# Attention rounds reordered, and the first norm's statistics of chunks 12 to 31 on ScalarE

**Trace summary.** One profiled execution on the slowest core, in us unless ns is written; L12 is line 12 of the kernel. 1 busy time (PEld: TensorE's weight loads), 2 busy tenths in 40 slices (PEclk: granted clock), 3 DMA queues, 4 the chain that ended last, 5 costly groups with the idle time before them and its releaser, 6 DMA issues.

```text
span 966.3 us, 15148 instructions; the slowest of 8 cores (958.5 to 966.3 us)
## 1 busy us (share of the span) xinstructions
PE 763.1 (79%) x4674; PEld 376.2 (39%) x4674; DVE 540.1 (56%) x1401; ACT 371.3 (38%) x720; POOL 88.3 (9%) x142
## 2 busy tenths in 40 slices
PE   1742688989988999898245667679979999999995
PEld 0621243444454445444122223234434444444442
DVE  2347667888888887777667888888440011100010
ACT  1312243554555555544455455456403310033000
POOL 6101000010000000000111011102301001100001
PEclk9998888999999999999657999989999999999998
DMA  9999990269999990002401254446496002110022
GB/s 174 167 206 221 213 182 27 89 176 110 110 110 110 111 125 8 1 1 32 90 33 66 99 185 168 162 173 218 176 293 239 1 1 44 24 20 1 10 34 44
DMA packets 32976, 102.78 MB, mean 106 GB/s; under 512 B 5377, under 2 KB 6657, under 8 KB 32386
## 3 DMA queue, kind: packets, MB, share of 16 engines
q0 software_dynamic: 17728, 58.99, 37.5%
q1 hardware_dynamic: 14978, 42.80, 12.1%
q10 hardware_dynamic: 192, 0.02, 0.0%
HBM read 108.34 MB, written 46.14 MB: 160 GB/s over the span
## 4 chain that ended last, share of the span: by engine, by line
PE 54%; DVE 19%; issue 15%; DMA 5%; ACT 3%; DVEq 1%; POOL 1%; another core or an unknown queue 1%; ACTq 0%; POOLq 0%
PE pX L1187 6%; PE pX L1320 6%; PE pCR L1320 6%; PE pCR L1187 5%; DMA WVb<-WV 5%; PE pVA L1145 4%; PE pVB L1147 4%; PE pCA L1335 3%; PE pVA L1335 3%; PE pCB L1336 3%; PE pVB L1336 3%; DVE cvt L941 2%; DVE p1s L634 1%; DVE h2x L965 1%; PE pCA L1179 1%
## 5 line engine op out<-in xcount | busy, mean ns | idle before, releaser
L1145 PE MATMUL pVA<-WVb,hT 128*128 128x512 bf16 x256 | 98.6, 385 | 0.3 <-DVE big L949 0.3
L1147 PE MATMUL pVB<-WVb,hT 128*128 128x512 bf16 x256 | 98.2, 384 | 0.0
L1187 PE MATMUL pX<-OWb,ob 128*128 128x512 bf16 x256 | 65.5, 402 | 17.3 <-DVE OWb L858 15.1
L1083 DVE TENSOR_TENSOR h<-pVA,Rb 128x512 f32<-128x512 f32 x4 | 2.8, 692 | 109.0 <-PE pVB L1338 109.0
L1320 PE MATMUL pX<-OWb,x 128*128 128x512 bf16 x256 | 61.4, 383 | 1.8 <-DVE OWb L1073 1.8
L1320 PE MATMUL pCR<-OWb,x 128*128 128x512 bf16 x256 | 61.3, 383 | 0.0
L1187 PE MATMUL pCR<-OWb,ob 128*128 128x512 bf16 x256 | 61.0, 381 | 0.0
L457 ACT ACTIVATE crbf<-kk 128x16 bf16<-128x16 f32 x32 | 6.9, 216 | 134.3 <-DVE kk L903 134.3
L622 ACT ACTIVATE WVb<-pX,hcol 128x512 bf16<-128x512 f32 x16 | 11.0, 687 | 97.6 <-PE pX L1320 97.6
L1187 PEld LDWEIGHTS pX<-OWb,ob 128*128 128x128 bf16 x256 | 25.8, 101 | 50.9 <-issue 23.7
L485 ACT ACTIVATE ob<-pX,bvF 128x128 bf16<-128x128 f32 x128 | 36.5, 368 | 23.3 <-PE pX L1173 23.3
(11 more groups left out here) (329 smaller groups left out, 1798.9 us busy)
## 6 DMA issues: line engine op xcount, KB each, us to landing
x<-x_in SPq DMA_DIRECT2D x32, 512.0 KB, 11.3
d_hw<-hw POOLq DMA_DIRECT2D x8, 2048.0 KB, 89.1
y<-x SPq DMA_DIRECT2D x32, 512.0 KB, 3.6
x<-d_hw POOLq DMA_DIRECT2D x8, 2048.0 KB, 12.9
x<-wmod POOLq DMA_DIRECT2D x24, 512.0 KB, 53.5
d_h<-ob SPq DMA_DIRECT2D x16, 256.0 KB, 2.0
WVb<-WV POOLq DMA_DIRECT2D x4, 512.0 KB, 40.7
OWb<-OW POOLq DMA_DIRECT2D x4, 512.0 KB, 70.1
```

Source lines behind the costliest of these rows:

```text
L1145: e.matmul(T["pVA"], T["hT"][:, j * 128:(j + 1) * 128], T["WVb"][:, j * 1024: j * 1024 + 512], start=(j == 0), stop=(j == 7))
L1147: m = e.matmul(T["pVB"], T["hT"][:, j * 128:(j + 1) * 128], T["WVb"][:, j * 1024 + 512: (j + 1) * 1024], start=(j == 0), stop=(j == 7))
L1187: m = e.matmul(T[bank], T["outT"][:, j * 128:(j + 1) * 128], T["OWb"][:, j * 1024 + half * 512: j * 1024 + half * 512 + 512], start=(j == ...
```

**Starting point.**

| | us |
|---|---|
| median of 3 runs (lowest, highest) | 967.5 (965.68, 967.63) |
| the profiled execution's own time | 968.33 |
| its span on the slowest core | 966.3 |
| PE busy | 763.1 (79%) |
| DVE busy | 540.1 (56%) |
| ACT busy | 371.3 (38%) |

**Reference program.**

```python
h = layernorm(x) * (1 + ca) + sa
cross, diag, extra = exp(clip(h @ k1.T + p1)), exp(clip(h @ k2.T)), exp(clip(h @ k3.T))
num = cumsum(cross * values) * p2e * extra + values * diag     # 16 heads x 64, values = h @ WV
den = cumsum(cross) * p2e * extra + diag
x = x + ga * ((num / den) @ OW)
h = layernorm(x) * (1 + cb) + sb
s = h @ routing_token              # a coordinate descent of 50 steps, then the top 1024 tokens
x = x + gb * (light_ffn(h) + heavy_ffn(h of the chosen tokens))
```

**Patch.**

- TensorE: the key sums of a round come after the first four eighths of the value projection and before the previous chunk's carry; they came after six eighths.
- VectorE: the denominator's steps are split up, with other small operations between them; the routing score goes behind the numerator; the residual's first half goes to the end of the previous round, its second half behind the gates; the semaphore waits are per step.
- The first norm's statistics of chunks 12 to 31 come from ScalarE (a sum over the row, then a sum of squares about the mean), with one small VectorE operation between; those of chunks 0 to 11 stay on VectorE.
- ScalarE norms the next chunk before the second variance, which is taken of chunk c-3 in place of c-2.
- The semaphores of the first weight loads are shared by pairs.

```diff
...
 def pool_program(e, T, S):
     for s8 in range(8):
-        e.dma_start(T["wq"][s8], T["wmod"][s8 * 128:(s8 + 1) * 128, 0:2048]).then_inc(S[f"wq{s8}"], 16)
+        e.dma_start(T["wq"][s8], T["wmod"][s8 * 128:(s8 + 1) * 128, 0:2048]).then_inc(S[f"wq{s8 // 2}"], 16)
     e.dma_start(T["idb"], T["c_id"]).then_inc(S["consts_pool"], 16)
     e.dma_start(T["Ub"], T["c_U"]).then_inc(S["consts_pool"], 16)
...
             e.copy(pdst[:, :, t, :], T[TRIG_BANKS[ser][t]][:, 0:256].rearrange("p (k n) -> p k n", k=8)).then_inc(S["pev"], 1)
     def first_rstd(g):
-        e.wait_ge(S["ln_mv"], 4 * g + 4)
         rs = T["rs1"][:, 4 * g: 4 * g + 4]
-        e.activation(rs, T["mv"][:, 8 * g + 1: 8 * g + 8: 2], AF.Ln, bias=T["kcol"][:, 2:3]).then_inc(S["act"], act.up())
+        if 4 * g < NBN:
+            e.wait_ge(S["ln_mv"], 4 * g + 4)
+            e.activation(rs, T["mv"][:, 8 * g + 1: 8 * g + 8: 2], AF.Ln,
+                         bias=T["kcol"][:, 2:3]).then_inc(S["act"], act.up())
+        else:
+            e.wait_ge(S["ln_sq"], 4 * g + 4 - NBN)
+            e.activation(rs, T["ssq"][:, 4 * g: 4 * g + 4], AF.Ln, scale=T["kcol"][:, 1:2],
+                         bias=T["kcol"][:, 2:3]).then_inc(S["act"], act.up())
         e.wait_ge(S["act"], act.n)
         e.activation(rs, rs, AF.Exp, scale=T["kcol"][:, 3:4]).then_inc(S["ln_rs"], 1)
+
+    def row_sum(n):
+        e.wait_ge(S["x", n % NXS], 16 * (n // NXS + 1))
+        if n > NBN:
+            e.wait_ge(S["ln_sq"], n - NBN)
+        e.wait_ge(S["ln_sum"], n - NBN)
+        e.activation(T["jkB"], xrow(T, n), AF.Identity, accum_out=T["ms"][:, n:n + 1]).then_inc(S["ln_sum"], 1)
+
+    def row_squares(n):
+        e.wait_ge(S["ln_mu"], n + 1 - NBN)
+        e.wait_ge(S["ln_sum"], n + 1 - NBN)
+        e.activation(T["jkB"], xrow(T, n), AF.Square, bias=T["nmu"][:, n:n + 1],
+                     accum_out=T["ssq"][:, n:n + 1]).then_inc(S["ln_sq"], 1)
 
     def normed(c):
...
         if c in RSTD_AT:
             first_rstd(RSTD_AT[c])
-        if c >= 2:
-            second_var(c - 2)
+        if c + 1 < NCH:
+            normed(c + 1)
+        if c >= 3:
+            second_var(c - 3)
         if c == 20:
             second_rstd(0)
-        if c + 1 < NCH:
-            normed(c + 1)
         if c == 1:
             for half, bank in enumerate(("pX", "pCR")):
...
         if c + 1 < NCH:
             turned(c + 1)
+        if NBN <= c + 8 < NCH:
+            row_squares(c + 8)
+        if NBN <= c + 9 < NCH:
+            row_sum(c + 9)
         if MOD_AT <= c < MOD_AT + 6:
             mod_copy(c - MOD_AT)
+    second_var(NCH - 3)
+    heads_out(NCH - 1)
     second_var(NCH - 2)
-    heads_out(NCH - 1)
     norm_sq(0)
     second_var(NCH - 1)
...
 TRIG_BANKS = (("pVA", "pVB"), ("pCA", "pCR"))
 MOD_AT = 2
-STATS_AT = [[4, 5], [6, 7], [8, 9], [10, 11]] + [[c + 8] if c + 8 < NCH else [] for c in range(4, NCH)]
+STATS_AT = [[4, 5], [6, 7], [8, 9], [10, 11]] + [[] for _ in range(4, NCH)]
 RSTD_AT = {2: 1}
 for _g in range(2, NCH // 4):
...
     amplitudes(1)
 
+    def first_half(c, h):
+        if h == 0:
+            e.wait_ge(S["x", c % NXS], 16 * (c // NXS + 1))
+            if c > 0:
+                e.wait_ge(S["ln_mv"], c)
+        e.bn_stats(T["bn"][:, 6 * h:6 * h + 6], xrow(T, c)[:, 512 * h:512 * h + 512]).then_inc(S["bn"], 1)
+
+    def first_merge(c):
+        e.wait_ge(S["bn"], 2 * c + 2)
+        e.bn_aggr(T["mv"][:, 2 * c: 2 * c + 2], T["bn"]).then_inc(S["ln_mv"], 1)
+
     def first_stats(c):
-        xc = xrow(T, c)
-        e.wait_ge(S["x", c % NXS], 16 * (c // NXS + 1))
-        if c > 0:
-            e.wait_ge(S["ln_mv"], c)
-        e.bn_stats(T["bn"][:, 0:6], xc[:, 0:512])
-        e.bn_stats(T["bn"][:, 6:12], xc[:, 512:1024]).then_inc(S["dve"], dve.up())
-        e.wait_ge(S["dve"], dve.n)
-        e.bn_aggr(T["mv"][:, 2 * c: 2 * c + 2], T["bn"]).then_inc(S["ln_mv"], 1)
+        first_half(c, 0)
+        first_half(c, 1)
+        first_merge(c)
+
+    def first_mean(n):
+        e.wait_ge(S["ln_sum"], n + 1 - NBN)
+        e.tensor_scalar(T["nmu"][:, n:n + 1], T["ms"][:, n:n + 1], -1.0 / D, None, ALU.mult).then_inc(S["ln_mu"], 1)
 
     def first_shift(g):
         e.wait_ge(S["ln_rs"], g + 1)
-        e.wait_ge(S["ln_mv"], 4 * g + 4)
-        e.scalar_tensor_tensor(T["nb1"][:, 4 * g: 4 * g + 4], T["mv"][:, 8 * g: 8 * g + 8: 2], -1.0,
-                               T["rs1"][:, 4 * g: 4 * g + 4], ALU.mult, ALU.mult).then_inc(S["ln_nb"], 1)
+        nb, rs = T["nb1"][:, 4 * g: 4 * g + 4], T["rs1"][:, 4 * g: 4 * g + 4]
+        if 4 * g < NBN:
+            e.wait_ge(S["ln_mv"], 4 * g + 4)
+            e.scalar_tensor_tensor(nb, T["mv"][:, 8 * g: 8 * g + 8: 2], -1.0, rs,
+                                   ALU.mult, ALU.mult).then_inc(S["ln_nb"], 1)
+        else:
+            e.wait_ge(S["ln_mu"], 4 * g + 4 - NBN)
+            e.tensor_tensor(nb, T["nmu"][:, 4 * g: 4 * g + 4], rs, ALU.mult).then_inc(S["ln_nb"], 1)
 
     for c in range(4):
...
         e.engine_nop().then_inc(S["gbb"], 1)
 
-    def residual(c):
+    def residual_a(c):
         xc = xrow(T, c)
         e.wait_ge(S["o_a"], c + 1)
+        if c > 0:
+            e.wait_ge(S["mean2"], c)
         e.scalar_tensor_tensor(xc[:, 0:512], T["pX"], 1.0, xc[:, 0:512], ALU.mult, ALU.add,
                                accum_out=T["sm"][:, 0:1]).then_inc(S["xh_a"], 1)
+
+    def residual_b(c):
+        xc = xrow(T, c)
         e.wait_ge(S["o_b"], c + 1)
         e.scalar_tensor_tensor(xc[:, 512:1024], T["pCR"], 1.0, xc[:, 512:1024], ALU.mult, ALU.add,
...
                                accum_out=T["s_sb"][:, c:c + 1]).then_inc(S["s1"], 1)
 
-    def shares(c):
-        dw = T["dw"]
+    def shares_open(c):
         e.wait_ge(S["dens"], c + 1)
         e.wait_ge(S["den_read"], c + 1)
         now, then = T["run"][:, (c % 2) * 16:(c % 2 + 1) * 16], T["run"][:, ((c + 1) % 2) * 16:((c + 1) % 2 + 1) * 16]
-        e.tensor_tensor(T["dc"], T["pTOT"][:, 64:80], now, ALU.add).then_inc(S["dve"], dve.up())
+        e.tensor_tensor(T["dc"], T["pTOT"][:, 64:80], now, ALU.add).then_inc(S["den_s"], 1)
         e.tensor_tensor(then, T["pTOT"][:, 80:96], now, ALU.add).then_inc(S["den_read"], 1)
+
+    def shares_past(c):
         e.wait_ge(S["dw"], c + 1)
-        e.wait_ge(S["dve"], dve.n)
-        e.tensor_tensor(T["dc"], T["dc"], dw[:, 16:32], ALU.mult).then_inc(S["dve"], dve.up())
-        e.wait_ge(S["dve"], dve.n)
-        e.tensor_tensor(T["dc"], T["dc"], dw[:, 0:16], ALU.add).then_inc(S["dve"], dve.up())
-        e.wait_ge(S["dve"], dve.n)
-        e.reciprocal(T["rd"], T["dc"]).then_inc(S["dve"], dve.up())
-        e.wait_ge(S["dve"], dve.n)
+        e.wait_ge(S["den_s"], 4 * c + 1)
+        e.tensor_tensor(T["dc"], T["dc"], T["dw"][:, 16:32], ALU.mult).then_inc(S["den_s"], 1)
+
+    def shares_own(c):
+        e.wait_ge(S["den_s"], 4 * c + 2)
+        e.tensor_tensor(T["dc"], T["dc"], T["dw"][:, 0:16], ALU.add).then_inc(S["den_s"], 1)
+
+    def shares_inverse(c):
+        e.wait_ge(S["den_s"], 4 * c + 3)
+        e.reciprocal(T["rd"], T["dc"]).then_inc(S["den_s"], 1)
+
+    def shares_close(c):
+        e.wait_ge(S["den_s"], 4 * c + 4)
         if c > 0:
             e.wait_ge(S["t1"], c)
             e.wait_ge(S["t2"], c)
-        e.tensor_tensor(T["ab"].rearrange("p (k h) -> p k h", k=2), dw.rearrange("p (k h) -> p k h", k=2),
-                        T["rd"].unsqueeze(1).to_broadcast([128, 2, 16]), ALU.mult).then_inc(S["dve"], dve.up())
+        e.tensor_tensor(T["ab"].rearrange("p (k h) -> p k h", k=2), T["dw"].rearrange("p (k h) -> p k h", k=2),
+                        T["rd"].unsqueeze(1).to_broadcast([128, 2, 16]), ALU.mult).then_inc(S["ab"], 1)
 
     def weighted(c):
...
         if c > 0:
             e.wait_ge(S["ot_b"], c)
-        e.wait_ge(S["dve"], dve.n)
+        e.wait_ge(S["ab"], c + 1)
         e.tensor_tensor(heads(T["t2"][:, 0:512], 8), heads(T["pVA"], 8), per_head(T["ab"][:, 0:8], 8), ALU.mult)
         e.tensor_tensor(heads(T["t2"][:, 512:1024], 8), heads(T["pVB"], 8), per_head(T["ab"][:, 8:16], 8),
...
     scored = 0
     for c in range(NCH):
-        if c >= 2:
-            residual(c - 2)
+        ahead = STATS_AT[c][0] if STATS_AT[c] else None
         gates(c)
         if c >= 2:
+            residual_b(c - 2)
+        shares_open(c)
+        if ahead is not None:
+            first_half(ahead, 0)
+        shares_past(c)
+        if ahead is not None:
+            first_half(ahead, 1)
+        shares_own(c)
+        if c >= 2:
             second_mean(c - 2)
+        if NBN <= c + 8 < NCH:
+            first_mean(c + 8)
+        if ahead is not None:
+            first_merge(ahead)
+        shares_inverse(c)
         if c == MOD_AT + 2:
             scale_row()
-        while c >= MOD_AT + 2 and scored <= c - 2:
-            score(scored)
-            scored += 1
-        shares(c)
+        shares_close(c)
         weighted(c)
         own_part(c)
...
             out_gain()
```

(29 more changed lines are left out.)

**Forecast.** The prediction took a TensorE-VectorE ring to bound the attention rounds: some 28 rounds at 0.85 us each save 24 us, the 5.0 us wait stays, 967.5 - 24 = 943.5 us, range 936 to 954.

**Outcome.** Run time went down by 2.7%.

The kernel took 940.58 us (median of 4 runs, 939.61 to 941.06) against 967.57 us measured beside it: ratio 0.9726, 95% interval [0.9707, 0.9745], 27.0 us less. The profiled execution took 940.45 us.

What follows compares the result with a forecast made beforehand.

Steps and rivals of the forecast that it cites:

- this ring: Attention rounds: key sums, VectorE's denominators and weighted values, then TensorE's cumulative sums bound one pass, 11.10 us.
- this move: TensorE's key sums issued before the carry pair and four value matmuls, 1.3 us earlier in each attention round.
- The gain of a steady round: Attention rounds: nearly the whole 1.0 us wait for weighted values can go; 0.85 us in some 28 rounds, 24 us.
- A second reading: End of a round: weighted values handed over near 300.3, TensorE's own work ending near 300.5, so nearly no wait left.
- The one wait of 5.0 us: TensorE's single longest wait for the weighted values among 29 in the attention rounds; claimed to stay, 5.0 us.
- its relief: VectorE in attention rounds: loses the statistics, two passes over half a row each round; no separate gain given.
- ScalarE fitted: ScalarE before the exponentials: 2.7 us of added square and sum just fits in about 2.8 us of remaining idle time.
- The other side of the forecast: ScalarE's added passes come late; TensorE stalls 0.3 us longer than saved in 24 rounds: 975 us; slower chance 0.04.

**Why the prediction was right, with terms mis-sized.**

**The main cause is the place of the key sums.** In each attention round TensorE's cumulative sums need the weighted values from VectorE, VectorE weights them only behind the denominators, and these need the key sums, which TensorE issued behind six eighths of the value projection. The usual round took 10.74 us, of which TensorE waited 0.97 for the weighted values. With the sums 1.3 us earlier it takes 10.12 us and waits 0.34. Moving them alone, with nothing else changed, brought 951.0 us, 16.1 of the 27 us; putting them back in the finished change brought 962.9 us. The forecast named this ring, from the sums through VectorE's weighting and back to TensorE, and this move, and that step was right.

**The gain of a steady round was put too high.** The forecast took 0.85 us in some 28 rounds, 24 us. The 22 rounds from chunk 9 on gained 15.0 us, 0.68 each: 0.62 in the usual round, the rest from a few long ones. The step that failed is the period that the gain was taken from. The forecast had the cumulative sums of the new round start near 300.5, which is 10.12 us behind 290.38 and just what the usual round takes now; but it compared this with the round it had measured, of 11.10 us, one of three such long rounds among these 22, and not with the usual 10.74. A second reading failed without harm to the number: it had TensorE's own work end last, 1.7 us behind the last value matmul, with the whole wait gone. In the kernel after this work ends 1.3 us behind it (transposes until 277.03, last value matmul until 275.69), as it did in the round that the forecast read (300.16 and 298.82). What ends 1.7 us behind it is the weighting, which needs 1.3 us and two hand-overs. That is the 0.34 us of wait left.

**The one wait of 5.0 us did not stay.** The forecast kept it as it was. It is the round of chunk 4, in which three overdue scores of 1.28 us each stood ahead of the denominators. The cumulative sums of this round in the kernel before, and then in the kernel after, where the record of the first of the two matmuls is missing, so that about 1.8 us of the 2.01 are wait:

```profile
148.71 0.59 PE L1179 MATMUL pCA<-cvt,Ub 128*128 128x512 bf16 x1 [5.04 <-DVE cvt L941]
```

```profile
144.42 0.38 PE L1249 MATMUL pCB<-cvt,Ub 128*128 128x512 bf16 x1 [2.01 <-DVE cvt L993]
```

That round went from 16.55 to 13.30 us, the next from 14.70 to 12.09. With the second mean, the score's weight row and the score put back ahead of the denominators they are 16.92 and 14.61, so it is their new place that took most of this wait away. With the key sums moved alone the round of chunk 4 stayed at 16.56 us. The two rounds are the largest part of the 8.4 us that the start of chunk 9 gained on the slowest cores; cores of one execution differ there by 5 to 7 us, but their medians gained 7.7.

**The end of the attention was missing from the sum.** ScalarE used to take the square of chunk 30 ahead of the last head outputs, for which TensorE waited 2.19 us. Now it goes behind them, and TensorE waits 0.59 us. The stretch behind the last cumulative sums fell from 513.7 to 509.5 us, and with the square put back it is 513.1 and the kernel took 945.1 us, 4.5 more. The four rows are the last output projection of the kernel before, of the kernel after, and of two cores of the kernel with the square put back, the slowest and core 1 (stretch, its length, busy us of PE, PEld, DVE, ACT and POOL with their instructions, granted clock, DMA share, GB/s):

```profile
460.30:465.70 5.40, 5.30 (x16) 1.92 (x16) 2.11 (x4) 2.11 (x6) 1.98 (x4) 0.68 1.08 191
```

```profile
435.30:439.00 3.70, 3.61 (x16) 1.47 (x16) 3.53 (x6) 2.45 (x7) 0.00 (x0) 1.00 1.11 141
```

```profile
438.70:443.50 4.80, 4.80 (x16) 1.79 (x16) 2.04 (x4) 2.03 (x6) 1.66 (x4) 0.73 1.14 206
```

```profile
439.00:443.50 4.50, 3.61 (x16) 1.50 (x16) 2.82 (x5) 2.21 (x7) 1.18 (x3) 1.00 1.13 198
```

On the slowest cores, behind the wait of 2.19 us, the same 16 matmuls run for a part at the lower level, 1.2 GHz, and keep TensorE busy for 5.3 or 4.8 us in place of 3.6. The Trainium skill, "TensorE: Matmul & The Clock Gate", Part 1, says that the array runs at 1.2 GHz after idling and at 2.4 GHz when busy; the granted clock on the slowest cores agrees, while core 1 kept the full clock behind the same wait.

With the square put back the wait is there on all eight cores, but the clock is lower in the projection on six of them only. There the stretch behind the last cumulative sums is 513.1 to 514.5 us; on the two others it is 509.4, as in the kernel after (508.4 to 510.3), though their head outputs come 1.6 us late as well. So between these two kernels the fall of the clock, and not the later head outputs, goes with the 4 us. That it explains the end in general is not shown: with the statistics moved alone and the square ahead, five cores kept the clock through the projection and took 511.2 to 515.3 us.

**Taking statistics from VectorE is worth next to nothing by itself.** VectorE was busy 26.07 us of 30 in steady rounds, and the forecast counted its relief as help without a price. Moved alone, the statistics changed the time by 1.6 us (ratio 0.9985 [0.9975, 0.9995]), and the kernel before already showed why: its last eight rounds carry no statistics and take the same 10.74 us. The relief counts once the key sums are early: put back on VectorE in the new order they make the rounds 10.39 to 10.75 us, 5.3 us in the 22 rounds. The Trainium skill, "Perfetto Trace Analysis", section "Identifying the Most-Contended Engine", advises to optimize the engine with the highest occupancy first, and not to judge TensorE by matmul busy time. By that rule VectorE, 87% busy against 48% for TensorE's weight loads (14.39 us of 30), comes first. The page's other measure for TensorE, its arithmetic against the peak, is not in the profile; an estimate from the rows, 36 full-width matmuls a round that start 0.216 us apart, is 7.8 us of 10.74, 72%, and leaves VectorE first. The measurement differs from the rule, since relief of VectorE alone brought 0.15%. The same page's section "Optimization Strategy" goes on to the gaps and what they wait for, on the engine so chosen; followed on TensorE instead, this gave the right place.

**ScalarE fitted, as forecast.** It stands idle 0.77 us before the exponentials, where it had 4.39, and its results are there 0.7 us before the key sums want them. The other side of the forecast, a stall at the key sums, did not come about.

That the total came out near, 27.0 against 24 us, is luck in part: errors of both signs met. At the measured 0.68 us the forecast's 28 rounds give 19 us, 5 less than it took. What it had put at nothing gave 3.3 us in the round of the long wait and 4.2 us at the end, and the round after the long wait gave 1.9 us more than a usual one.

The parts can't be added up. Undoing the key sums, the place of mean and score, the statistics and the last square costs 22, 14, about 11 (two runs that agree within 1.4 us; 8 by the median core) and 4.5 us, 52 in all against 27. In the 22 rounds from chunk 9 on the first three cost 16.8, 6.7 and 5.3 us, 28.8 against 15.0 gained. This fits chains of nearly equal length, where undoing one brings its wait back in full whatever the others do; no run here tests it by undoing two at once. The split of the residual and ScalarE's new order of norm and variance were not undone by themselves either, so what they are worth stays open.

**What to carry to other kernels.**

When an engine waits once each round, follow the ring to the producer whose place in its own queue is free: moving three tiny matmuls ahead of six large ones bought 16 us, while taking 1.3 us of work a round from the busiest waiting partner bought 1.6. Measure the period of a usual round over many rounds, not of one, and price the irregular ones (first rounds, last round) by themselves, since an order that costs nothing in the steady rounds, as the score's did while the key sums were late, can put several overdue operations ahead of the critical one. A gap that stands in front of an operation that waits for nothing is a sign that the record before it is missing.

**What the runs showed of the hardware.**

- The kernel before has three rounds among the last 22 that are 0.36 us longer than the others, five rounds apart (10.74 and 11.10 us, by the start times of the cumulative sums). In each of the two that were looked at one step between two small dependent VectorE operations is that much longer: the wait before the shares is 0.59 in place of 0.24 us, and in the other round 0.46 us stand before a multiply of the denominators, where there is usually no wait. The slowest core of the kernel after has no such round, but it has such steps, five rounds apart too: from 293.93 and from 344.51 us the way from the first denominator operation to the shares is 1.8 us in place of 1.44. There it shortens VectorE's wait of 0.61 us for the values and costs nothing. What causes the long steps is not settled.
- A small operation of VectorE that needs the one before it starts later than that one's work alone would have it: in the denominators, 128x16 operations of 0.17 to 0.18 us start 0.28 us apart (298.39, 298.67 and 298.95 us in the kernel before). Other work fits into such gaps: from the first denominator operation to the shares the kernel after takes 1.44 us, and two passes over half a row put between the steps, 1.3 us of work, lengthened it by only 0.84 us, to 2.28.
- A wait of 2.2 us of TensorE ahead of the attention's last output projection was followed by a lower mean clock in it on six cores (0.73 on the slowest) and by the full clock on two (1.00 on core 1), in one execution of the kernel with the square put back.
